# Zero padding moved from the queries to the keys in the cross attention of a decoder layer

## The edit

The padded buffer (two copies of each pair, each with the other head's rows zero) is now the key buffer `ks`; `qs` holds both heads of a pair at once. A plain score product takes 128 query columns of both heads as weights and streams 512 columns, both copies of the keys: one matmul gives both heads for one half of the queries. The transposed scores are one product for each head, on that head's 51 rows of its 64-row half alone, with 256 columns. The banks and the probabilities change their order to match. GpSimd sets zeros and ones in the key buffer half by half, and no more in the query buffer. The copy of the turned values from PSUM goes from VectorE to ScalarE.

```diff
-        prob2 = arena[:, 0:4 * 4 * D].rearrange("p (n c h q) -> p n c h q", n=4, h=2, c=DC)
+        prob2 = arena[:, 0:4 * 4 * D].rearrange("p (n h c q) -> p n h c q", n=4, h=2, c=DC)
-        qs = [mid(f"qs{p}", [P, 2, NB * NPAIR, D], BF16) for p in range(3)]
-        ks = [mid(f"ks{p}", [P, NB * NPAIR, D], BF16) for p in range(3)]
+        qs = [mid(f"qs{p}", [P, NB * NPAIR, D], BF16) for p in range(3)]
+        ks = [mid(f"ks{p}", [P, 2, NB * NPAIR, D], BF16) for p in range(3)]
...
-                load_parts(sp, (ks[p], ks[p]), c_parts, t, s_ks[p])
-                load_parts(sp, (qs[p][:, 0], qs[p][:, 1]), x_parts, t, s_qs[p])
+                load_parts(sp, (ks[p][:, 0], ks[p][:, 1]), c_parts, t, s_ks[p])
+                load_parts(sp, (qs[p], qs[p]), x_parts, t, s_qs[p])
...
             for p in range(3):
-                pool.memset(ks[p][:, :, :], 1.0).then_inc(s_zero, 1)
+                for r in range(2):
+                    pool.memset(ks[p][HALF * r:HALF * (r + 1), r], 1.0).then_inc(s_zero, 1)
+                    pool.memset(ks[p][HALF * (1 - r):HALF * (2 - r), r], 0.0).then_inc(s_zero, 1)
+                pool.wait_ge(s_zero, 5 * p + 4)
                 pool.memset(vs[p][:, :, :, HD:VW], 1.0).then_inc(s_zero, 1)
-                pool.memset(qs[p][:, :, :, :], 0.0).then_inc(s_zero, 1)
+                pool.wait_ge(s_zero, 5 * p + 5)
...
-            def head_scores(u, t, b, h, p):
-                pe.wait_ge(s_mx, H * u + h + 1)
-                r, j = h % 2, b * NPAIR + h // 2
-                for c in range(DC):
-                    mm = pe.matmul(sS[h % 2][:, c * D:(c + 1) * D], qs[p][:, r, j, c * P:(c + 1) * P], ks[p][:, j, :],
-                                   start=True, stop=True)
-                mm.then_inc(s_sc, 1)
+            def pair_scores(u, t, b, n, p):
+                pe.wait_ge(s_mx, H * u + n + 1)
+                c, j = n % DC, b * NPAIR + n // DC
+                pe.matmul(sS[c][:, :], qs[p][:, j, c * P:(c + 1) * P], ks[p][:, :, j, :], start=True, stop=True).then_inc(s_sc, 1)
...
                 for c in range(DC):
-                    mm = pe.matmul(sT[k % 2][:, c * 2 * D:(c + 1) * 2 * D], ks[p][:, j, c * P:(c + 1) * P], qs[p][:, :, j, :],
-                                   start=True, stop=True)
+                    for r in range(2):
+                        at, rows = (r * DC + c) * D, slice(HALF * r, HALF * r + KM)
+                        mm = pe.matmul(sT[k % 2][:, at:at + D], ks[p][rows, r, j, c * P:(c + 1) * P], qs[p][rows, j, :],
+                                       start=True, stop=True)
                 mm.then_inc(s_tp, 1)
...
+            def copy_values(t, p):
+                act.wait_ge(s_v2p, t + 1)
+                act.copy(vs[p][:, :, :, 0:HD], b7[:, 0:D].rearrange("p (c n d) -> p c n d", c=DC, d=HD)).then_inc(s_v2, 1)
...
                     exps(u, 3)
+                    if left and b == 0:
+                        copy_values(t + 1, (p + 1) % 3)
...
-            def copy_values(t, p):
-                dve.wait_ge(s_v2p, t + 1)
-                dve.tensor_copy(vs[p][:, :, :, 0:HD], b7[:, 0:D].rearrange("p (c n d) -> p c n d", c=DC, d=HD)).then_inc(s_v2, 1)
```

More of the change, by code:

```diff
@@ L500, in _ @@
                     step(2 * i + p, p, True, i)
-            sp.wait_ge(s_zero, 9)
+            sp.wait_ge(s_zero, 15)
             load2(0, 0)
@@ L511, in place_rows @@
                 for r in range(2):
-                    sp.dma_start(qs[p][HALF * r + KS:HALF * r + KM, r, b * NPAIR:(b + 1) * NPAIR, :],
+                    sp.dma_start(qs[p][HALF * r + KS:HALF * r + KM, b * NPAIR:(b + 1) * NPAIR, :],
                                  nrow2[n * r:n * (r + 1), :]).then_inc(s_nr, 16)
@@ L874, in weigh2 @@
                     mm = pe.matmul(b0[32 * n:32 * n + 32, g * D:(g + 1) * D], vs[p][:, c, b * H + h, :],
-                                   prob2[:, h // 2, c, h % 2, :], start=(c == 0), stop=(c == DC - 1))
+                                   prob2[:, h // 2, h % 2, c, :], start=(c == 0), stop=(c == DC - 1))
                 if c == DC - 1:
@@ L919, in ahead @@
                             for h in heads:
-                                head_scores(u + 2, t + 1, b, h, p1)
+                                pair_scores(u + 2, t + 1, b, h, p1)
                     pair_scores_T(u, b, 1, p)
@@ L957, in step2 @@
                         for h in range(2):
-                            head_scores(u + 3, t + 1 + b, 1 - b, h, p2 if b else p1)
+                            pair_scores(u + 3, t + 1 + b, 1 - b, h, p2 if b else p1)
                     turn_sums(u, b)
             def first_scores(n):
-                head_scores(n // H, 0, n // H, n % H, 0)
+                pair_scores(n // H, 0, n // H, n % H, 0)
             turn_max(T - 1)
@@ L993, in _ @@
                 if 22 <= n < 24:
-                    head_scores(2, 1, 0, n - 22, 1)
+                    pair_scores(2, 1, 0, n - 22, 1)
             pe.wait_ge(s_w2a, len(TURNED))
@@ L1270, in exps @@
                 act.wait_ge(s_pg, 2 * u + k // 2 + 1)
-                act.activation(prob2[:, k, :, :, :].rearrange("p c h q -> p (c h q)"), sT[k % 2][:, :], ACT.Exp,
+                act.activation(prob2[:, k, :, :, :].rearrange("p h c q -> p (h c q)"), sT[k % 2][:, :], ACT.Exp,
                                scale=SCALE).then_inc(s_ex, 1)
@@ L1297, in _ @@
                     rows(0)
+                if n == 19:
+                    copy_values(0, 0)
             exps(0, 0)
@@ L1473, in head_max @@
                     dve.wait_ge(s_n2, 4 * u - 4)
-                dve.tensor_reduce(nmax2[b][:, :, h % 2, h // 2], sS[h % 2][:, :].rearrange("p (c f) -> p c f", c=DC), AX.X,
+                dve.tensor_reduce(nmax2[b][:, h % DC, :, h // DC], sS[h % DC][:, :].rearrange("p (r f) -> p r f", r=2), AX.X,
                                   ALU.max, negate=True).then_inc(s_mx, 1)
-            def copy_values(t, p):
-                dve.wait_ge(s_v2p, t + 1)
-                dve.tensor_copy(vs[p][:, :, :, 0:HD], b7[:, 0:D].rearrange("p (c n d) -> p c n d", c=DC, d=HD)).then_inc(s_v2, 1)
             def normalise(u, t, b):
@@ L1524, in step2 @@
                             head_max(u + 2, b, h)
-                            if h == 5 and b == 0:
-                                copy_values(t + 1, (p + 1) % 3)
                     if left > b:
@@ L1541, in _ @@
                 head_max(n // H, n // H, n % H)
-                if n == 13:
-                    copy_values(0, 0)
             for h in range(2):
```

## What the kernel has to compute

```python
def _L0_xattn_ref(q, k, v, gamma):
    B, Dq, Lq = q.shape                      # 32, 64, 256
    h, dq = 8, Dq // 8                       # 8 heads, inner size 8
    qh = q.reshape(B, h, dq, Lq)
    kh = k.reshape(B, h, dq, Lk)
    vh = v.reshape(B, h, dv, Lk)
    qk = jnp.einsum('bhdq,bhdl->bhql', qh, kh) * scale
    sm = jax.nn.softmax(qk, axis=-1)
    ret = jnp.einsum('bhql,bhdl->bhdq', sm, vh)
    return gamma * ret.reshape(B, Dv, Lq)
```

## Baseline

| what | value |
|---|---|
| device time, median of 3 runs | 908.94 us (907.39 to 909.25) |
| the profiled execution's own time | 908.9 us |
| its span in the trace | 906.8 us |
| mean granted TensorE clock | 0.984 of full speed |
| PE busy | 852.4 us (94%) |
| PEld busy | 560.9 us (62%) |
| DVE busy | 493.5 us (54%) |
| ACT busy | 378.5 us (42%) |
| POOL busy | 269.1 us (30%) |
| L831, plain scores, 512 matmuls of 256 columns | 79.5 us busy, 275 ns mean |
| L862, transposed scores, 256 matmuls of 512 columns | 72.9 us busy, 383 ns mean |
| L874, weighing | 77.9 us busy |
| L1271, exponentials, 128 of 1024 elements a row | 126.7 us busy, 1015 ns mean |
| L1474, maxima, 256 of 512 elements a row | 164.5 us busy, 685 ns mean |

### One profiled run, no edit

How to read it: one execution, slowest core, us unless ns; L and a number is a source line. 1 busy time by engine, 2 the same in 40 slices (tenths; PEclk the granted TensorE clock), 3 DMA queues, 4 the chain that set the end, 5 groups by cost and what they waited for, 6 DMA issues and landing times.

```text
span 906.8 us, 18444 instructions
## 1 busy us (share of the span) xinstructions
PE 852.4 (94%) x5206; PEld 560.9 (62%) x5207; DVE 493.5 (54%) x1262; ACT 378.5 (42%) x761; POOL 269.1 (30%) x491
## 2 busy tenths in 40 slices
PE   4999999689999999998999999999999999999995
PEld 2677677564444444444677777776776767777664
DVE  2566666568878788884774333322222222257563
ACT  1333333266666766666223242333333333322221
POOL 9344334211111111112237773000000000177772
PEclk8999999899999999999899999999999999999998
DMA  8666666852433424300002222333333333233331
GB/s 209 143 149 161 165 151 159 199 117 50 96 67 75 94 48 94 78 21 2 2 32 101 95 105 72 91 100 97 93 102 95 99 98 93 68 108 101 106 110 39
DMA packets 94482, 88.00 MB, mean 97 GB/s; under 512 B 12700, under 2 KB 83052, under 8 KB 94444
## 3 DMA queue, kind: packets, MB, share of 16 engines
q1 hardware_dynamic: 67648, 51.26, 23.1%
q10 hardware_dynamic: 20460, 18.95, 7.1%
q0 software_dynamic: 6336, 17.31, 6.1%
HBM read 51.04 MB, written 36.04 MB: 96 GB/s over the span
## 4 chain that ended last, share of the span: by engine, by line
PE 81%; POOL 5%; DVE 4%; issue 4%; ACT 3%; DMA 2%; SPq 1%; POOLq 0%; DVEq 0%; ACTq 0%
PE bank L1114 11%; PE bank L1037 10%; PE bank L1129 8%; PE bank L874 8%; PE bank L831 6%; PE bank L862 6%; PE bank L714 4%; POOL back L666 4%; PE bank L1054 4%; PE bank L761 3%; PE bank L1108 3%; PE bank L1121 2%; ACT arena L1271 2%; PE bank L1056 2%; PE bank L750 2%
## 5 line engine op out<-in xcount | busy, mean ns | idle before, releaser
L1474 DVE TENSOR_REDUCE nmax<-bank 128x2 f32<-128x512 f32 x256 | 164.5, 685 | 43.5 <-PE bank L831 41.2
L1037 PE MATMUL bank<-w13T,aT_all 128*128 128x352 f32 x448 | 154.5, 468 | 0.0
L666 POOL DMA_INDIRECT back<-y_rows,slot_i x66 | 67.0, 1016 | 237.4 <-DMA y_rows<-yg 218.5
L1271 ACT ACTIVATE arena<-bank 128x1024 f32<-128x1024 f32 x128 | 126.7, 1015 | 8.8 <-PE bank L862 8.7
L1114 PE MATMUL bank<-w13T,xgT 128*128 x324 | 111.3, 466 | 0.1
L1313 ACT ACTIVATE dsilu<-bank 128x176 f32<-128x176 f32 x112 | 35.6, 318 | 149.9 <-PE bank L1037 149.8
L1037 PEld LDWEIGHTS bank<-w13T,aT_all 128*128 128x128 f32 x448 | 80.7, 193 | 27.1 <-issue 1.5
L831 PE MATMUL bank<-ks,qs 128*128 128x256 bf16 x512 | 79.5, 275 | 7.9 <-DMA qs<-spare 6.4
L1129 PE MATMUL bank<-w2T,hidT 128*128 x324 | 83.3, 379 | 0.6 <-ACT hidT L1352 0.6
L874 PE MATMUL bank<-arena,vs 128*32 128x256 f32 x1024 | 77.9, 389 | 0.2
L1746 DVE TENSOR_TENSOR hid<-bank,silu 128x176 f32<-128x176 f32 x81 | 27.7, 342 | 92.3 <-ACT silu L1348 92.3
(11 more groups left out here) (182 smaller groups left out, 1269.4 us busy)
## 6 DMA issues: line engine op xcount, KB each, us to landing
xg<-spare SPq DMA_DIRECT2D x81, 128.0 KB, 2.1
y_rows<-yg ACTq DMA_DIRECT2D x81, 128.0 KB, 1.8
spare<-w2T SPq DMA_DIRECT2D x64, 128.0 KB, 2.3
qs<-spare SPq DMA_DIRECT2D x32, 256.0 KB, 4.2
spare<-w2T SPq DMA_DIRECT2D x64, 96.0 KB, 3.7
ks<-spare SPq DMA_DIRECT2D x32, 192.0 KB, 3.3
aT_all<-in_L_ffn_w ACTq DMA_DIRECT2D x16, 352.0 KB
w2T<-in_ctx SPq DMA_DIRECT2D x32, 64.0 KB, 3.2
```

The source lines that it names most:

```text
L666: pool.indirect_dma_start(out=back[t % 3][:, k, :], out_offset=None, in_=y_rows[:, :], in_offset=bass.IndirectOffsetOnAxis(ap=slot_i[:, n: ...
L1037: mm = pe.matmul(bUp[n % 3], aT_all[:, t, c, :], w13T[:, 2 * m + h, c, :], start=(c == 0), stop=(c == DC - 1))
L1271: act.activation(prob2[:, k, :, :, :].rearrange("p c h q -> p (c h q)"), sT[k % 2][:, :], ACT.Exp, scale=SCALE).then_inc(s_ex, 1)
L1474: dve.tensor_reduce(nmax2[b][:, :, h % 2, h // 2], sS[h % 2][:, :].rearrange("p (c f) -> p c f", c=DC), AX.X, ALU.max, negate=True).then_i ...
```

## On the chip

The kernel now needs 1.1% less time.

The changed kernel takes 898.4 us (median of 4 runs, 896.85 to 901.02) against 908.8 us (4 runs, 907.39 to 909.25) for the kernel before. The ratio is 0.9891, with a 95% interval of 0.9863 to 0.9919: about 1.1%, or 10 us, faster. The profiled execution has a span of 897.8 us against 906.8.

What follows compares the result with a forecast made beforehand. The cross attention loop was taken as bound by ScalarE and TensorE together, with TensorE nearly full. From 908.9 us, 12.8 us came off for 32 halves and 1 us was added for memsets: 897 us, 889 to 906 in 8 of 10 cases.

Steps and rivals of the forecast that it cites:

- the main term of the sum: Cross attention: 0.4 us saved in each half (one 64-row batch element), 12.8 us over 32 halves.
- Half rows of bf16 run side by side: Transposed scores on TensorE: 16 products of 256 columns on 64 rows, alternating, so two row halves run at once.
- The rival: Transposed scores: bf16 half-row products don't overlap and doubled weight loads show, half exposed, giving 920 us; slower had chance 0.09.
- Two pairs' transposed scores fall from 0.92 us on the chain to about 0.5: Cross attention on TensorE: 0.92 us on the chain should become about 0.5, TensorE gaining some 0.8 us per half.
- The loop is closed by ScalarE and TensorE together: Cross attention, 7.02 us per half: ScalarE copies, takes four exponentials, then waits 1.87 us for the weighing matmuls.
- The half step falls by 0.4 us: Cross attention loop: only part of TensorE's gain shortens it, estimated at 0.4 us per half from three waits.
- 0.21 us of waiting ahead of the second exponential: ScalarE's wait for transposed scores between its first two exponentials in each half, expected to go: 0.21 us.
- 0.1 us at the row copy: ScalarE's copy of the turned maxima, behind the transposed scores, expected to gain about 0.1 us per half.
- 0.1 us of waiting for VectorE: Cross attention loop: about 0.1 us per half of waiting for VectorE, expected to go.
- VectorE loses the value copy, which helps a little: Cross attention: ScalarE makes the value copy inside its 1.87 us wait; part of about 0.1 us less waiting for VectorE.
- The plain scores as two products of 512 columns bring nothing: Cross attention on TensorE: four products of 256 columns become two of 512, half the weight loads; no gain expected.
- GpSimd's longer memsets: Setup: 2048-element memsets replace each half of the 3.51 us one, two more added; work starts some 6 us later, 1 us allowed.

## Afterwards

### Why the prediction was right

The prediction was 897 us, 889 to 906, and faster. The time was 898.4 us. The direction and its cause were right; the main term of the sum, the gain in the cross attention, was about twice too large. The 7 us that were gained there would have given some 902 us. That the time came within 2 us of the forecast is in part luck: the rest came from outside the stage.

The main cause: the transposed scores of two heads now run at the same time on the two 64-row halves of TensorE's array. With that edit alone on the kernel before, the time was 898.4 us, the whole gain. With the changed kernel's products spread over all 128 rows again, equal in number and columns, it was 905.84 us, and the ratio to the kernel before was 0.9991, within noise of 1. Four products took 0.61 us on full rows and 0.39 us on half rows, though one by itself took 273 and 271 ns; on half rows they started in pairs, 3 ns apart. The Trainium skill, page "TensorEngine Tiling (Array Packing)", section "Key Properties", says that different tiles can execute weight loads and matmuls in parallel. The trace agrees, with four loads done in 0.12 us against 0.33.

Step by step:

- *Half rows of bf16 run side by side as float32 ones did in the self attention.* Right. The rival, that doubled weight loads would show and make the kernel slower (920 us), fell: the four loads took 0.12 us, and the kernel got faster.
- *Two pairs' transposed scores fall from 0.92 us on the chain to about 0.5, and TensorE gains 0.8 us a half step.* A half step is the work for one of the 32 batch elements. A little too large: two pairs took 0.60 us, with a wait for the first exponential in it. From their start to the next instruction, the four pairs of a half step took 1.89 us before (0.44 + 0.91 + 0.54) and 1.25 us after (0.32 + 0.60 + 0.33), so 0.64 us were freed. One likely reason is in the loads: behind the half-row group the next full-row weight load comes after 0.21 us of idle time with no wait that the profile shows, where it came after 0.12 us behind full rows (336.07 to 336.19 us in the kernel before). The section "Key Properties" of that page of the Trainium skill says that a change of tiling mode drains the array. The 0.09 us more agree with it, though no run here measured a drain by itself.
- *The loop is closed by ScalarE and TensorE together.* Right. After the change the half step is copy and first exponential (0.48 + 1.03 us), the third pair's scores, the plain scores and the turned maxima (with the waits 1.24 us, 336.94 to 338.18), the row copy (0.26), two exponentials (1.92), and weighing with plain scores between (1.87, 340.36 to 342.23). This is 6.80 us, the distance from one copy of the sums to the next.
- *The half step falls by 0.4 us, as 0.21 us of waiting ahead of the second exponential, 0.1 us at the row copy and 0.1 us of waiting for VectorE go.* This is the term that was mis-sized: the half step fell from 7.00 to 6.78 us, 0.22 us, so 32 of them give 7 us and not 12.8. Of the three parts only the one at the row copy came: with the third pair's scores shorter, the row copy followed the first exponential after 1.24 us and not 1.35, 0.11 us less. The 0.21 us gap stayed. VectorE's waits bought nothing by themselves: with half of the maxima's work left out the gap vanished in one half step of two, and the half step still took 6.76 us, since the row copy then waited for the turned maxima. The gap and the row copy lie on two parallel paths between the first exponential and the third, so they can't be added. With the turned maxima issued earlier alone the half step took 6.77 us; only with both 6.62. The other 0.11 us came from a place that wasn't in the sum: the first exponential no longer waits for its own scores (0.48 us behind the copy of the sums and not 0.59).
- *VectorE loses the value copy, which helps a little.* No help is seen: with the value copy back on VectorE the half step was 6.78 us, as with the whole change, and the time 899.23 us, with a ratio to the kernel before of 0.9887 to 0.9949 against 0.9863 to 0.9919.
- *The plain scores as two products of 512 columns bring nothing.* Right: the changed kernel with its transposed scores on all 128 rows still had them, and its half step was that of before, 7.00 us. With half rows alone and the plain scores as before it was 6.79 us, against 6.78 with the whole change.
- *GpSimd's longer memsets delay its first real work by some 6 us, and cost 1 us.* Its first cast came 7.0 us later. No cost is seen at the start of the cross attention, nor could one of 1 us be told from the spread there. GpSimd's first variance work came 0.7 us later (34.74 instead of 34.04 us), yet the first copy of the sums started 1.5 us earlier. Over all traces of kernels with the new memsets it started at 205.7 to 208.5 us, with the old ones at 207.2 and 210.3.

So the sum was 12.8 - 1 = 11.8 us against 10.4 us between the medians. Between the two traces it is 9.0 us, of which 6.8 are shown to lie in the cross attention. The other 2.2 us lie ahead of it and behind it, where the change touches nothing but GpSimd's setup, and they aren't explained: executions differ by that much there. The medians' further 1.4 us can come from a mix of granted clocks: the kernel before took 907.98 to 910.38 us in 8 runs with a mean clock of 0.983 to 0.985, and 902.67 to 907.38 us in 7 runs with 0.986 to 0.990.

### What to carry to other kernels

Where two heads or batches stand in the two row halves of the array, don't pad one operand with zeros to run them as one: give each half its own product. Here the halves alternated and wrote to different banks; no run tried it otherwise. The plain scores kept their padding in every run, so nothing here shows what theirs costs.

Ask of each wait that a change would remove whether it lies on the loop, and what the loop would wait for next. Gaps of different engines inside one loop are often parallel, and then they can't be added: take the longest path with the new durations, link by link, and compare its sum with the period.

### What the runs showed of the hardware

Some executions lose about 4.5 us at the start of the expert stage, which follows the cross attention, and this doesn't go with the kernel. The time from the last copy of the sums to the last gate activation falls into two groups: 471.0 (before), 470.2 (after), 470.6 and 470.6 us (the two with halved maxima), against 465.8 (half rows alone), 466.0 (full rows), 466.7 (value copy back) and 466.1 us (turned maxima first). The granted clock between 400 and 440 us goes with it: 0.89, 0.87, 0.87 and 0.91 in the first group, 1.00 in all of the second. The stretches of 10 us show it, first in the changed kernel (span; busy us of PE, PEld, DVE, ACT and POOL; clock, DMA share, GB/s):

```profile
410.00:420.00 10.00, 8.24 (x77) 4.98 (x78) 6.60 (x20) 6.44 (x9) 3.41 (x12) 0.95 0.00 1
420.00:430.00 10.00, 8.31 (x30) 5.99 (x31) 4.64 (x25) 1.83 (x5) 1.56 (x4) 0.67 0.00 0
430.00:440.00 10.00, 10.00 (x50) 7.60 (x49) 8.13 (x29) 2.55 (x7) 2.78 (x6) 0.86 0.01 2
```

then with half rows alone:

```profile
420.00:430.00 10.00, 7.42 (x56) 5.09 (x48) 5.70 (x28) 3.85 (x7) 2.78 (x11) 1.00 0.00 0
430.00:440.00 10.00, 9.51 (x55) 7.61 (x56) 9.42 (x36) 2.93 (x8) 2.81 (x7) 1.00 0.01 3
```

The first trace falls for a part of these stretches to the lower level of 1.2 GHz, the second stays at 2.4, although TensorE was less busy in it (7.42 us of 10 from 420 us on, against 8.31). The profiles of before and after are both of the group with the dip, so the comparison of their spans is fair; a comparison of one trace with and one without it would be off by 4.5 us, more than half of what this change is worth in its stage.

The mean granted clock of whole executions shows it within one kernel. Of the 15 runs of the kernel before, the 8 slower ones had a mean clock of 0.983 to 0.985 and the 7 faster ones 0.986 to 0.990; the means of their times are 909.0 and 905.9 us. The changed kernel took 899.5 and 901.02 us at 0.984 and 0.985, and 896.85 and 897.3 us at 0.988 and 0.990. Compared at like clocks, by the means of these groups, the change is worth 8.7 to 8.9 us. The kernel with half rows alone ran four times at 0.987 and 0.988, with a mean of 898.7 us against 905.9 for the kernel before at 0.986 and above, which is 7.3 us. So a part of the 10 us between medians of few runs is a matter of which clocks they drew.
